# A fourth slot for activated expert tiles in a selective-scan and mixture-of-experts layer

## The chip, the cores and the metric

One core of a Trainium2 chip runs the whole kernel. The metric is the device time of one execution in microseconds (us); lower is better. All data are float32.

## What is computed

The input x is 4 sequences of 1024 rows of 128 features. Two blocks follow each other, each with a layer norm ahead of it and a residual around it:

```python
x = x + attn(layernorm(x))       # selective scan with 16 states, per sequence
x = x + ffn(layernorm(x))        # shared expert + 8 routed experts, the best 2 of each row

# attn
x_dbl = x @ W_x;  delta = softplus(x_dbl[..., :64] @ W_dt + b_dt);  B, C = the rest
y = selective_scan(x, delta, -exp(A_log), B, C, D)
out = y @ W_out + b_out
# ffn, hidden width 64 for each expert
shared  = silu(X @ sW1 + sb1) @ sW2 + sb2
gates   = top2(sqrt(softplus(X @ routing_W + expert_bias)))      # 0 for the other experts
routed  = sum_e gates[e] * (silu(X @ rW1[e] + rb1[e]) @ rW2[e] + rb2[e])
```

## The kernel before, in words

The 4096 rows are cut into 8 units (v = 0 to 7) of 512 rows, four tiles of 128. The scan's decays make everything but the last 256 rows of each sequence contribute only its direct term, so units 0 to 5 need just a matmul with the centred output weights (attn_out), and the tail (units 6 and 7) gets the real scan, in four classes of states with windows of 192, 112, 56 and 32 rows. A flag tested at the end starts a general branch if that shortcut doesn't hold; with these inputs it isn't run.

Each unit then goes through the feed-forward block. In order: attn_out(u) on TensorE (L920, L923), residual1 on VectorE (L1199, L1204), norms on VectorE and GpSimd (L1141, L1145, L420, L422), scale2 on ScalarE (L636), turn2 on TensorE (transposes, L876), evac2, the copy out of PSUM (L615 on ScalarE, L1215 on VectorE), router (L953) and up(v,k) for k = 0 to 4 (L964): the hidden layer in five matmuls, each k holding two experts, k = 4 the shared one. silu(v,k) on ScalarE (L645) writes the activated tile to gt in SBUF. gate(v,h) on VectorE (L1378) multiplies it with gates that are spread over the partitions; down(v) on TensorE (L979) contracts it with w2 in 40 matmuls; residual2 (L1383, L1391) adds and SP stores (L345).

The gates travel through memory: gate_rows (L326) writes them out, widen(v) on the SP queue reads them back spread over partitions in eight loads (L335) and, with a ninth (L339), puts the rows for the experts' second biases into gt. One row of ones, filled once at L544, serves the shared bias. choose, exponents, softplus and roots make the gates of a round of two or three units.

gt has SLOTS slots, and unit v uses slot v % SLOTS. A slot is free once the down matmuls of the unit that had it are done. f_dn counts downs, and before(v) is v for the eight units, so silu(v) waits until down(v-3) is done:

```python
past(act, f_dn, before(v - 2) if v >= SLOTS else 0)      # L643; L338 is the same on SP
```

An engine runs its instructions in the written order of its block. Around the change these orders are:

```text
TensorE : ... up(4,0) down(1) up(4,1) up(4,2) up(4,3) turn2(5) up(4,4) router(5) up(5,0) up(5,1)
          turn_gates(1) up(5,2) down(2) up(5,3) up(5,4) attn_out(6) attn_out(7) down(3) turn2(6) up(6,0) ...
ScalarE : ... scale2(5) silu(4,0) skip(0) silu(4,1) silu(4,2) skip(1) evac2(5) weight(2) exponents(1)
          roots(1) silu(4,3) gates_out(1) silu(4,4) weight(3) silu(5,0) silu(5,1) scale2(6) silu(5,2) ...
```

up(v,k) goes to one of three PSUM banks in turn and waits until the silu three before it is done (f_silu). attn_out(6) waits until the four sum_class steps on VectorE (L1303, L1319) have put the scan's result into yT.

Other buffers that the change touches: mask, ones with a zero at each sequence's end, read by the backward scans that make tsu (L1238), of which only the first half is ever indexed; tw, the step times x (L499), read by scan_inputs (L1276); tab, the logarithms that end in the step sizes tdl (L1234); average and dwout, read by the first matmuls, which centre weights (L992 to L997); yo, the two output buffers, of which index 1 is first stored to by residual2(1); gbc, used by the general branch alone.

Of the kernel before, what the change touches and what calls it, by code (L numbers as in the profile page):

```python
# [11 lines left out]
P = 128  # L12
# [12 lines left out]
TAIL = 256  # L25

B, L, DM, R, N, E, H = 4, 1024, 128, 64, 16, 8, 64
T = L // P
# [9 lines left out]
EB = P // H  # L38
KX = H + E + 1
SEG = TAIL + 1  # L40
SLOTS = 3
FEATS = 4

ROUNDS = ((0, 1, 2), (3, 4, 5), (6, 7), (8, 9, 10), (11, 12, 13), (14, 15))
# [9 lines left out]
def build(nc, x, xT, w_first, w_ffn, w_attn, w_low, w_down, out):  # L54
# [11 lines left out]
    with ctx:  # L66
        def sb(name, shape, dt=F32):
            return ctx.enter_context(nc.sbuf_tensor(name, shape, dt))

        def sem(name):  # L70
            return ctx.enter_context(nc.semaphore(name))

        def sems(names):
            return [sem(n) for n in names.split()]
# [2 lines left out]


        ident = sb("ident", [P, P])
        average = sb("average", [P, P])  # L80
        first = sb("first", [P, sum(n for _, n in W_FIRST)])
        ffn = sb("ffn", [P, sum(n for _, n in W_FFN)])
        attn = sb("attn", [P, sum(n for _, n in W_ATTN)])
# [12 lines left out]
        wx, bdt, alog = columns(attn, W_ATTN)  # L96
        raw = ffn[:, 0:(E + 1) * H + E]
        ramp = sb("ramp", [P, E])
        mask = sb("mask", [P, B * SEG])
        wstate = sb("wstate", [P, 2 * N])  # L100
        wcomb = sb("wcomb", [P, P])
        dwout = sb("dwout", [P, P])
        cwout = sb("cwout", [P, P])
        centred = sb("centred", [P, (E + 1) * H + E])
        w1, rwT = centred[:, 0:(E + 1) * H], centred[:, (E + 1) * H:]
# [18 lines left out]
        tab = sb("tab", [P, B, TAIL])  # L124
        tdl = sb("tdl", [P, B, SEG])
        tsu = sb("tsu", [P, B, SEG])
        tw = sb("tw", [P, B, TAIL])
        rows = sb("rows", [2 * N, B, TAIL])
        yT = sb("yT", [P, B, TAIL])
        gprod = sb("gprod", [P, len(CLASSES), B])  # L130
# [6 lines left out]
        fc = sb("fc", [P, total])  # L137
# [27 lines left out]
        gTs = sb("gTs", [E * ROUND, P])  # L165
        gt = sb("gt", [P, SLOTS, NK, HT])
        gwide = sb("gwide", [P, 2, NB, HT])
        yo = sb("yo", [P, 2, TH, P])
        gates_row = nc.dram_tensor("gates_row", [2 * U, E, HT], F32).ap()

        def cut(t, at, n):
            return t[:, at:at + n]

        def tiles(v):
            return v.rearrange("p (t q) -> p t q", q=P)

        def per_seq(v):
            return v.rearrange("p (b w) -> p b w", b=B)


        tex = per_seq(cut(fa, 0, B * TAIL))
        txn = tiles(cut(fv, 0, TB * P))
        xT1 = cut(fs, 0, UA * HT).rearrange("p (u n) -> p u n", u=UA)
# [10 lines left out]
        gst = sb("gst", [P, T, 6])  # L194
        gmv = sb("gmv", [P, T, 2])
        grs = sb("grs", [P, T])
        gbc = sb("gbc", [P, T, 2 * N])
        gbn = sb("gbn", [P, 2, T])
        gan = sb("gan", [P, 1])

# [32 lines left out]
        f_up, f_silu, f_g, f_dn, f_out, f_row = sems("f_up f_silu f_g f_dn f_out f_row")  # L233
        f_wide = [[sem(f"f_wide{h}_{k}") for k in range(NB // 2)] for h in range(2)]
        f_rows = [sem(f"f_rows{s}") for s in range(SLOTS)]
        waited = sem("waited")
# [6 lines left out]
        def past(eng, semaphore, count):  # L243

            if not (isinstance(count, int) and count <= 0):
                eng.wait_ge(semaphore, count)
# [12 lines left out]
        def before(v):  # L259

            return v + v // U
# [42 lines left out]
        def _(sp):  # L304
# [25 lines left out]
            def widen(v):  # L330

                past(sp, f_g, 2 * (v - 1))
                for e in range(E):
                    i = H * (e % EB)
                    sp.dma_start(gwide[i:i + H, v % 2, e // EB, :],  # L335
                                 gates_row[v, e:e + 1, :].to_broadcast([H, HT]))\
                      .then_inc(f_wide[v % 2][e // (2 * EB)], 16)
                past(sp, f_dn, before(v - 2) if v >= SLOTS else 0)  # L338
                sp.dma_start(gt[H:H + E, v % SLOTS, NB, :], gates_row[v]).then_inc(f_rows[v % SLOTS], 16)  # L339

            def store(v):
# [32 lines left out]

            gate_rows(0)
            widen(0)
            states_to_rows()
            widen(1)
            spread_C(0)
            spread_B(0)  # L380
            store(0)
            spread_C(1)
            spread_B(1)
            widen(2)
            spread_B(2)
            spread_C(3)
# [214 lines left out]
        def _(act):  # L601
# [38 lines left out]
            def silu(v, k):  # L640
                j = NK * v + k
                act.wait_ge(f_up, j + 1)
                past(act, f_dn, before(v - 2) if v >= SLOTS else 0)  # L643
                n = P if k < NB else H
                act.activation(gt[0:n, v % SLOTS, k, :], bank[0:n, 2 + j % 3, :], ACT.Silu,  # L645
                               bias=b1[0:n, k:k + 1]).then_inc(f_silu, 1)

            def silus(v):
                for k in range(NK):
                    silu(v, k)  # L650
# [93 lines left out]
            evac2(0)  # L744
            to_silu()
            silu(0, 0)
            evac2(1)
            scale2(2)
            silu(0, 1)
            silu(0, 2)  # L750
            silu(0, 3)
# [848 lines left out]
```

## Time and profile before

| what | us |
|---|---|
| median of 3 runs | 150.8 (150.12 to 152.55) |
| profiled execution, its own time | 150.86 |
| span of its trace | 149.0 |
| TensorE matmul busy | 112.5 (75%) |
| VectorE busy | 104.9 (70%) |
| ScalarE busy | 76.1 (51%) |
| GpSimd busy | 54.6 (37%) |

The span runs from the first to the last instruction of the trace; the run's own time is 1.86 us more than it. Times of rows are counted from the span's start. Busy shares are averages over the whole span: the engines take turns at being the one that the others wait for, so the rows that matter are those of the places where the slot is waited for.

### The profile page before, as it was taken

The numbers are of one execution on the slowest core, as the hardware profiler recorded it, in microseconds if no ns is written. First come the engines' busy times: TensorE is split into PE (matmuls) and PEld (weight loads), VectorE is DVE, ScalarE is ACT, GpSimd is POOL, SyncE is SP. The second block draws the span as 40 slices with busy tenths as digits, with TensorE's granted clock in tenths as the row PEclk, the third lists the DMA queues.
The fourth block names the chain that finished last, engine by engine and source line by source line (L and its number), as shares of the span: only waits on it lengthen the run. The fifth ranks groups of instructions, "written<-read, shape, count | busy, mean of one in ns | idle before, by whom it ended". The sixth has DMA issues, their size and how long they took to land.

```text
span 149.0 us, 2062 instructions
## 1 busy us (share of the span) xinstructions
PE 112.5 (75%) x588; PEld 76.5 (51%) x588; DVE 104.9 (70%) x276; ACT 76.1 (51%) x137; POOL 54.6 (37%) x95
## 2 busy tenths in 40 slices
PE   0297399996878779079995069957959999969780
PEld 0176263651342755055942027916937949539780
DVE  0559899585953999997979999999985830263420
ACT  2410779587799899944097632030089482330000
POOL 6595689977137499742003300000330400000000
PEclk9999999999999999856999655999999999995998
DMA  4999000000045376279976704664364021656121
GB/s 96 387 387 354 2 0 2 0 0 0 18 145 192 81 199 226 73 154 274 257 166 126 115 7 92 224 186 152 94 190 147 7 70 34 199 193 223 43 80 42
DMA packets 17776, 19.51 MB, mean 131 GB/s; under 512 B 2784, under 2 KB 11296, under 8 KB 17760
## 3 DMA queue, kind: packets, MB, share of 16 engines
q1 hardware_dynamic: 17248, 18.76, 43.6%
q10 hardware_dynamic: 512, 0.56, 1.6%
q8 instruction: 7, 0.11, 0.3%
q14 instruction: 9, 0.07, 0.2%
HBM read 16.88 MB, written 2.43 MB: 130 GB/s over the span
## 4 chain that ended last, share of the span: by engine, by line
PE 37%; DVE 29%; DMA 10%; issue 7%; SPq 5%; ACT 5%; POOL 3%; DVEq 0%; ACTq 0%; POOLq 0%
PE bank L964 14%; PE bank L979 13%; DVE gt L1378 6%; SPq L335 5%; PE bank L953 5%; DMA gwide<-gates_row 4%; DVE gprod L1258 3%; DVE fv L1283 3%; DMA gates_row<-gTs 3%; DMA xa<-in_x 2%; DVE st L1141 2%; DVE fv L1303 2%; PE bank L876 2%; ACT xn L636 2%; DVE fs L1290 2%
## 5 line engine op out<-in xcount | busy, mean ns | idle before, releaser
L964 PE MATMUL bank<-xT,centred 128*128 128x512 f32 (+1 forms) x80 | 43.8, 657 | 11.5 <-ACT gt L645 8.5
L979 PEld LDWEIGHTS bank<-w,gt 128*128 128x128 f32 (+1 forms) x320 | 40.0, 203 | 9.2 <-issue 3.8
L979 PE MATMUL bank<-w,gt 128*128 128x128 f32 (+1 forms) x320 | 41.3, 289 | 3.5 <-DMA gt<-gates_row 1.4
L645 ACT ACTIVATE gt<-bank,ffn 128x512 f32<-128x512 f32 (+1 forms) x40 | 26.2, 681 | 22.6 <-PE bank L964 11.4
L1378 DVE TENSOR_TENSOR gt<-gt,gwide 128x1024 f32<-128x1024 f32 x16 | 22.0, 1385 | 16.3 <-DMA gwide<-gates_row 16.3
L964 PEld LDWEIGHTS bank<-xT,centred 128*128 128x128 f32 (+1 forms) x80 | 12.8, 190 | 23.9 <-ACT gt L645 14.5
L636 ACT ACTIVATE xn<-ra,rs 128x128 f32<-128x128 f32 x32 | 10.2, 389 | 13.4 <-POOL rs L422 13.4
L420 POOL TENSOR_TENSOR rs<-mv,epsv 128x4 f32<-128x4 f32 x14 | 3.4, 245 | 36.0 <-DVE mv L1145 36.0
L422 POOL TENSOR_TENSOR rs<-rs,mhalf 128x4 f32<-128x4 f32 x14 | 14.9, 1065 | 1.1
L953 PEld LDWEIGHTS bank<-centred,xT 128*128 128x128 f32 x64 | 8.7, 209 | 8.4 <-DVE xT L1215 5.4
L953 PE MATMUL bank<-centred,xT 128*128 128x8 f32 x64 | 8.7, 265 | 4.6 <-DVE xT L1215 4.6
L465 POOL TENSOR_TENSOR ra<-xa,first 128x512 f32<-128x512 f32 x8 | 9.6, 1205 | 0.0
L920 PE MATMUL bank<-cwout,fs 128*128 128x128 f32 x48 | 7.8, 312 | 1.2 <-DVE ra L1199 0.8
L920 PEld LDWEIGHTS bank<-cwout,fs 128*128 128x128 f32 x48 | 6.8, 217 | 3.4 <-issue 3.3
L1283 DVE TENSOR_TENSOR_SCAN fv<-fa,fv 128x896 f32<-128x896 f32 (+2 forms) x4 | 8.3, 2085 | 0.0
L1141 DVE BATCH_NORM_STATS2 st<-xa 128x6 f32<-128x128 f32 x24 | 5.1, 276 | 4.5 <-DMA xa<-in_x 4.5
L1199 DVE SCALAR_TENSOR_TENSOR ra<-bank,rs,ra 128x128 f32<-128x128 f32 x24 | 6.7, 341 | 1.8 <-PE bank L920 1.4
L674 ACT ACT_TABLE_LOAD x6 | 7.7, 1283 | 0.1
L671 ACT ACT_TABLE_LOAD x6 | 7.7, 1283 | 0.1
L479 POOL TENSOR_SCALAR lgr<-lg 128x96 f32<-128x96 f32 (+1 forms) x3 | 1.3, 426 | 16.7 <-DVE lg L1324 16.7
L1141 DVE BATCH_NORM_STATS2 st<-ra 128x6 f32<-128x128 f32 x32 | 6.9, 278 | 0.1
L876 PE MATMUL bank<-ident,xn 128*128 128x128 f32 x32 | 5.0, 280 | 2.1 <-ACT xn L636 2.1
(112 smaller groups left out, 136.8 us busy)
## 6 DMA issues: line engine op xcount, KB each, us to landing
gwide<-gates_row SPq DMA_DIRECT2D x64, 128.0 KB, 3.0
xa<-in_x SPq DMA_DIRECT2D x8, 256.0 KB, 5.9
out<-yo SPq DMA_DIRECT2D x16, 128.0 KB, 2.0
fs<-in_xT SPq DMA_DIRECT2D x6, 256.0 KB, 6.4
fc<-states_row SPq DMA_DIRECT2D x9, 64.0 KB, 3.1
fv<-states_row SPq DMA_DIRECT2D x9, 64.0 KB, 2.8
fc<-states_row SPq DMA_DIRECT2D x2, 224.0 KB, 4.4
fv<-states_row SPq DMA_DIRECT2D x2, 224.0 KB, 6.0
```

The source lines that it names most:

```text
L422: pool.tensor_tensor(rs, rs, mhalf[:, 0:n], ALU.pow).then_inc(ready, 1)
L465: pool.tensor_tensor(unit(ra, u), unit(xa, u), bout[:, :].unsqueeze(1).to_broadcast([P, TH, P]), ALU.add).then_inc(res_init, 1)
L636: op = act.activation(xn2[:, v % 2, t, :], unit(ra, v)[:, t, :], ACT.Copy, scale=rs2[:, v % 2, t:t + 1])
L645: act.activation(gt[0:n, v % SLOTS, k, :], bank[0:n, 2 + j % 3, :], ACT.Silu, bias=b1[0:n, k:k + 1]).then_inc(f_silu, 1)
L876: mm = pe.transpose(bank[:, 0, P * t:P * t + P], tile(t), ident[:, :])
L920: mm = pe.matmul(dst, xT1[:, u, P * t:P * t + P], cwout[:, :], start=True, stop=True)
L953: mm = pe.matmul(bank[:, 7, at + E * t:at + E * t + E], xT2[:, v % FEATS, P * t:P * t + P], rwT, start=True, stop=True)
L964: pe.matmul(bank[0:m, 2 + j % 3, :], w1[:, P * k:P * k + m], xT2[:, v % FEATS, :], start=True, stop=True).then_inc(f_up, 1)
L979: mm = pe.matmul(bank[:, down_bank(v, t), P * t:P * t + P], gt[0:n, v % SLOTS, k, P * t:P * t + P], w2[0:n, k, :], start=(k == order[0]), ...
L1141: q = dve.bn_stats(st[:, slot, t, :], src[:, t, :])
L1283: dve.tensor_tensor_scan(flat(fv, c), flat(fa, c), flat(fv, c), 0.0, ALU.mult, ALU.add)\
L1378: dve.tensor_tensor(g, g, gwide[:, v % 2, ks, :], ALU.mult).then_inc(f_g, 1)
```

## The change

gt gets four slots, so the two waits on f_dn (ScalarE's L643 and SP's L338) ask for the down of four units back in place of three, and the fill of ones is as much longer. To make room, mask is halved to the part that is read, tw becomes another name of tab, average and dwout lie in the second half of yo, and gbc lies in fc. No engine's order changes.

```diff
-SLOTS = 3
+SLOTS = 4
...
-        average = sb("average", [P, P])
...
-        mask = sb("mask", [P, B * SEG])
+        mask = sb("mask", [P, B // 2 * SEG])
...
-        dwout = sb("dwout", [P, P])
...
-        tw = sb("tw", [P, B, TAIL])
...
+        tw = tab
+        average, dwout = yo[:, 1, 0, :], yo[:, 1, 1, :]
...
-        gbc = sb("gbc", [P, T, 2 * N])
+        gbc = cut(fc, L, T * 2 * N).rearrange("p (t n) -> p t n", n=2 * N)
...
-                past(sp, f_dn, before(v - 2) if v >= SLOTS else 0)
+                past(sp, f_dn, before(v - SLOTS + 1) if v >= SLOTS else 0)
...
-                past(act, f_dn, before(v - 2) if v >= SLOTS else 0)
+                past(act, f_dn, before(v - SLOTS + 1) if v >= SLOTS else 0)
```

## Rows read from the trace of the kernel before

**Rows 1.** Waits of all engines: us in total, times, longest us.

```profile
ACT gt L645 <- PE bank L979: 10.9, 2, 6.5
```

**Rows 2.** The page, part 4: the chain's share by engine.

```profile
PE 37%; DVE 29%; DMA 10%; issue 7%; SPq 5%; ACT 5%; POOL 3%; DVEq 0%; ACTq 0%; POOLq 0%
```

**Rows 3.** Timeline of ScalarE: start us, us, what, count, [idle before, releaser].

```profile
68.58 1.26 ACT L636 ACTIVATE xn<-ra,rs 128x128 f32<-128x128 f32 x4
74.28 0.69 ACT L645 ACTIVATE gt<-bank,ffn 128x512 f32<-128x512 f32 x1 [4.44 <-PE bank L979]
...
75.48 1.26 ACT L645 ACTIVATE gt<-bank,ffn 128x512 f32<-128x512 f32 x2
...
77.31 0.58 ACT L615 COPY xT<-bank 128x512 f32<-128x512 f32 x1
...
89.12 1.25 ACT L718 ACTIVATE fs<-fs,logh 128x1152 f32<-128x1152 f32 x1
96.87 1.26 ACT L645 ACTIVATE gt<-bank,ffn 128x512 f32<-128x512 f32 x2 [6.50 <-PE bank L979]
107.75 1.28 ACT L636 ACTIVATE xn<-ra,rs 128x128 f32<-128x128 f32 x4 [9.61 <-POOL rs L422]
```

**Rows 4.** Timeline of TensorE's matmuls, 36 to 149 us.

```profile
57.65 1.96 PE L964 MATMUL bank<-xT,centred 128*128 128x512 f32 x4
...
68.05 1.67 PE L964 MATMUL bank<-xT,centred 128*128 128x512 f32 x2
69.56 4.63 PE L979 MATMUL bank<-w,gt 128*128 128x128 f32 x40
74.02 2.74 PE L964 MATMUL bank<-xT,centred 128*128 128x512 f32 x6
...
86.00 2.07 PE L964 MATMUL bank<-xT,centred 128*128 128x512 f32 x2 [5.85 <-ACT gt L645]
...
91.14 5.63 PE L979 MATMUL bank<-w,gt 128*128 128x128 f32 x40
97.61 2.13 PE L964 MATMUL bank<-xT,centred 128*128 128x512 f32 x4 [0.84 <-ACT gt L645]
101.41 2.05 PE L923 MATMUL bank<-first,yT 128*128 128x128 f32 x16 [1.67 <-DVE yT L1319]
103.36 5.11 PE L979 MATMUL bank<-w,gt 128*128 128x128 f32 x40
```

**Rows 5.** The chain that ended last: start us, us, what.

```profile
76.76 0.44 PE bank L876 x4
...
101.06 0.30 DVE yT L1319
...
108.06 0.98 ACT xn L636 x3
```

**Rows 6.** Timeline of the SP queue, the ninth load of widen(5).

```profile
110.00 0.48 SPq L339 DMA_DIRECT2D gt<-gates_row  x1
```

**Rows 7.** Timeline of GpSimd in the first 22 us.

```profile
1.87 1.37 POOL L544 MEMSET gt<- 32x1536 f32 x1 [0.21 <-POOL logh L539]
4.36 0.34 POOL L516 MEMSET ramp<- 128x1 f32 x8 [1.12 <-DMA first<-in_w_first]
...
18.36 0.95 POOL L519 MEMSET mask<- 128x1028 f32 x1
...
21.07 0.20 POOL L420 TENSOR_TENSOR rs<-mv,epsv 128x4 f32<-128x4 f32 x1 [0.51 <-DVE mv L1145]
```

**Rows 8.** Stretches: length, busy of PE, PEld, DVE, ACT, POOL, clock, DMA.

```profile
62.00:63.00 1.00, 0.00 (x0) 0.00 (x0) 1.00 (x1) 0.99 (x2) 0.50 (x2) 0.76 0.86 254
...
64.17:69.34 5.17, 5.17 (x13) 2.92 (x14) 4.10 (x12) 2.31 (x5) 2.43 (x2) 0.50 0.97 221
...
86.00:93.20 7.20, 6.21 (x15) 3.54 (x16) 7.17 (x9) 1.99 (x3) 0.00 (x0) 0.50 0.27 51
98.90:101.41 2.51, 0.84 (x3) 0.00 (x1) 2.31 (x7) 0.00 (x0) 0.00 (x0) 1.00 0.64 198
```

## The prediction

> **What bounds the kernel now.** The change gives ScalarE a fourth slot to write into, so I looked first for the time that the third slot's shortage costs, and then asked who wants that time. The view of who waited for whom gives the first answer in one row [rows 1]: the activation at L645 waited for the down matmuls of L979 twice, 10.9 us together, 6.5 us the longer. Naively read, that is 7% of the span, to be had for a buffer. Next come the order of time on ScalarE and on TensorE, to find the two places, and then the chain that ended last, to see whether either lies on it. By engine the chain is 37% TensorE, 29% VectorE and only 5% ScalarE [rows 2]; that small share is the first sign that ScalarE's waits are not what the end depends on.
>
> Which waits are the slot's follows from the code. Before, silu(v) needs down(v-3) done; after, down(v-4). So silu(3) loses its wait and silu(4) to silu(7) each wait for one unit less. Silu(3) never stood on it: down(0) is ahead of up(3,0) in TensorE's written order, so it is done before silu(3,0) has an input at all. Silu(6,0) sits behind scale2(7), which needs VectorE's results (ScalarE's wait ending at 107.75 is of that kind [rows 3]), and down(3), which it needed, ends at 103.36 + 5.11 = 108.47 [rows 4], ahead of silu(6,0). Silu(7,0) is released by its own up matmul. There remain silu(4,0) at 74.28, behind 4.44 us of idleness, and silu(5,0) at 96.87, behind 6.50 us [rows 3]: 4.44 + 6.50 = 10.94, the whole of the row in [rows 1].
>
> **Silu(4,0).** It needs up(4,0), whose matmuls run from 68.05 to 69.72, and ScalarE is free from scale2(5) at 68.58 + 1.26 = 69.84 [rows 3, 4]. The slot it reuses was read by down(0), long done. So it moves from 74.28 to about 69.85, 4.4 us earlier, and skip(0) behind it as well. The next one, silu(4,1), needs up(4,1). TensorE's written order puts that behind down(1), which ends at 69.56 + 4.63 = 74.19, so up(4,1) ends near 75.1 [rows 4]. Silu(4,1) thus moves from 75.48 to 75.1, some 0.4 us, and silu(4,2), behind up(4,2) that ends near 76.0, by less. The copy evac2(5) waits for transposes that end at 76.76 + 0.44 = 77.20, and it started at 77.31 [rows 3, 5]. What is left of 4.4 us there is about 0.1 us at most. Does TensorE gain instead? Up(4,3) must find silu(4,0) done, and did, at 74.97; the six matmul rows from 74.02 stand without a wait [rows 4]. After 77.3 ScalarE has weight(2), a table load and the router's exponents, 0.1 us earlier at most, while the chain there is VectorE's own sequence up to the last sum. Worth to the end: 0.
>
> **Silu(5,0) and (5,1).** After weight(3), 89.12 + 1.25 = 90.37, nothing keeps them [rows 3]: up(5,1), the later of the two inputs, is done at 86.00 + 2.07 = 88.07 and down(1) since 74.19 [rows 4]. They move from 96.87 to about 90.4, 6.5 us earlier. Behind them on ScalarE is scale2(6), which starts at 107.75 since it wants norms of VectorE's residual1(6) [rows 3]; ScalarE's idleness moves from before the two silus to after them. The one who waited for them is TensorE: up(5,3) came at 97.61 after 0.84 us idle [rows 4]. In the new order it starts right behind down(2), whose rows end at 91.14 + 5.63 = 96.77, so up(5,3) and (5,4) end at 96.77 + 2.13 = 98.90 in place of 99.74. This 0.84 us is all that the fourth slot hands to another engine. What is late next is attn_out(6), which already waits 1.67 us for yT and starts at 101.41 [rows 4]. The releaser is the last sum_class on VectorE, 101.06 + 0.30 = 101.36 in the chain [rows 5]. VectorE's work up to there (scans, products, sums) waits for no silu of unit 4 or 5: its gate(4) and gate(5) stand behind that sum in its order. So TensorE's wait grows from 1.67 to 2.51 us and attn_out(6) stays at 101.41. Gain at the end: 0.84 - 0.84 = 0. From there on every silu waits for its own up matmul or for scale2, not for a slot.
>
> **The rows loaded by SP.** The load of bias gates into gt (L339) has the same condition, relaxed likewise. It stands in the SP queue behind eight widening loads, which are behind the gates. The one of unit 5 was issued at 110.00, with no wait of its own [rows 6], and needed down(2), done at 96.77; the other seven stand as far from theirs, and no wait for TensorE is in SP's waits. Saved: 0. Nothing is added to the queue.
>
> **Fills on GpSimd.** The fill of ones (L544) covers four slots instead of three: 1536 elements took 1.37 us. The mask's 1028 took 0.95 and fall to 514 [rows 7]. The slope between the two rows is (1.37 - 0.95) / (1536 - 1028) = 0.83 ns an element, so the ones cost 512 x 0.83 = 0.43 us more and the mask 0.43 us less. The ones end at 3.24 and would end at 3.67. Behind them GpSimd waits 1.12 us for the first weights, up to 4.36 [rows 7], which hides the 0.43 with 0.69 to spare; uncovered, it would delay norm1(0) and put up to 0.43 us on the start. The mask's saving pulls the tail's norm forward, but the next norm after it waited 0.51 us for VectorE's statistics of unit 2 and starts at 21.07 either way [rows 7]. VectorE uses the tail's norm only behind those same statistics in its order, so it was ready 0.5 us before it could be used. Both count 0, with +0.43 and -0.43 as ends.
>
> **Shared room.** Averages and scaled output weights lie in yo's second half, first written by residual2(1), while their last readers are the first matmuls of the kernel and one subtraction. Step times x goes into tab, whose last reader (the sum that makes tdl) is already the operation that it waits for. The general branch's buffer moves too, but that branch is not run here. The added waits are none, and the instructions are the same ones at other addresses. No row shows what an address costs; I take 0, as the operations' forms, which the rows' durations follow, are unchanged, with the 0.7 us from the best run (150.12) to the middle one as a bound on either side.
>
> **Sum.** 0 (unit 4) + 0 (unit 5) + 0 (SP) + 0 (fills) + 0 (room). Against the profiled execution, 150.86 us with a span of 149.0, that gives 150.9; its own time is 0.06 over the median of the three runs, so I put the median after at 150.8.
>
> **A rule weighed.** The trace shows 10.94 us of waits for a slot beside a chain that goes through other engines [rows 1, 2]. The Trainium skill (Perfetto Trace Analysis, Optimization Strategy) says that repeated bubbles on the engine that should be saturated can mean too little SBUF for the next tile. By it one would look for a gain from the larger buffer, but its own condition fails: ScalarE is not the saturated engine in either place. What the gain would be if the bubble did count is rival 2.
>
> **Rivals.** 1: the 0.84 us reaches the end. It would need attn_out(6) to be free of VectorE, so the row with 1.67 us of waiting speaks against it; 150.0 us. 2: the two waits are worth what they measure, because something behind them that I take for hidden is late: at most 10.94 us, at least the larger wait's half, so 140 to 147.5, faster. Against it: silu(4,1) is bound by TensorE's order and scale2(6) by VectorE. 3, the slower side: TensorE's clock. It was at its upper level (2.4 GHz) until inside 62:63, having stood idle since 57.65 + 1.96 = 59.61 [rows 4], and ran at its lower (1.2 GHz) for 5.17 us of work from 64.17; a second stretch at the lower level, from 86.00, lasted 7.20 us [rows 8]. The change lengthens the idleness before attn_out(6) from 1.67 us, which the clock withstood, to 2.51 us; the fall in 62:63 came some 2.9 us after the work had ended. If it falls here, attn_out and down(3) run at half rate: 5.17 / 2 = 2.6 us, or 7.20 / 2 = 3.6 us, less the slack of down(3) before the normalised tiles, (108.06 + 0.98) - 108.47 = 0.57 us [rows 4, 5]. That gives +2.0 to +3.0: 152.8 to 153.8 us. It decides if the clock falls before attn_out(6) starts. For it: 2.51 is nearer to 2.9 than to 1.67. Against: in 98.90:101.41 the clock stood at its upper level all along, and afterwards TensorE does the same work around that stretch, only without the small gap ahead of up(5,3). 4: the slot doesn't free silu(4,0) because a bank or the order holds it too; the time is again 150.8.
>
> **How the numbers follow.** Forecast with rival 4: 0.78. Rival 1: 0.08. Rival 2: 0.03. Rival 3: 0.11, of which a third ends at or over the 2% line. The range is from 149.7 (rival 1 less 0.3, some of the bound for addresses) to 152.6 (the slowest of the three runs; most of rival 3 lies outside). This leaves out some 2 in 10. A difference under 2%, 3.0 us, can't be told from none here. Faster by more: rival 2, 0.03. Slower by more: 0.04 from rival 3, and 0.01 for addresses. Within 2%: 0.92.
>
> **What would show each step.** In the profile after: ScalarE's wait for L979 at L645 gone; silu(4,0) near 69.9 and two silus near 90.4; then ScalarE idle some 15 us up to scale2(6). On TensorE no idleness between down(2) and up(5,3), and a wait of about 2.5 us for yT before attn_out(6), which starts within 0.5 us of 101.4. The ones' fill at 1.8 us and the mask's near 0.53, with the wait for the first weights down to 0.7. The granted clock full from 99 to 109. I am wrong if attn_out(6) comes more than a microsecond earlier (the sums on VectorE then did depend on ScalarE), or if the clock falls ahead of down(3).

## The result and the profile after

| | executions | median us | lowest to highest |
|---|---|---|---|
| before | 4 | 150.46 | 150.03 to 152.55 |
| after | 4 | 151.95 | 151.46 to 152.97 |

The medians are 1.49 us apart, which is 1.0%. The ratio is 1.0125, with a 95% interval of 1.0071 to 1.0179. (Ratios and their intervals, here and below, are taken over the executions within 1.5% of their kernel's fastest, here without the 152.55; medians and scatter are of all.) The interval leaves out 1, so by these executions the changed kernel is slower, where no change was forecast; the time itself lies within the range given. The profiled execution of the changed kernel took 151.76 us with a span of 149.8, against 150.86 and 149.0.

First, did the change do what it says? ScalarE's waits in the profile after (us in total, times, longest):

```profile
ACT xn L635 <- POOL rs L421: 19.2, 4, 16.2
ACT gt L644 <- PE bank L963: 17.0, 15, 4.6
```

The wait for L979, now L978, is gone from L644 [rows 1]; what is left there is the wait for each activation's own input (L963). ScalarE's timeline (start, length, what, count, idle time before and its releaser) shows both silus where they were expected, and the idle time moved behind them:

```profile
70.55 0.67 ACT L644 ACTIVATE gt<-bank,ffn 128x512 f32<-128x512 f32 x1
...
78.09 0.59 ACT L614 COPY xT<-bank 128x512 f32<-128x512 f32 x1
...
90.94 1.25 ACT L644 ACTIVATE gt<-bank,ffn 128x512 f32<-128x512 f32 x2
108.44 1.28 ACT L635 ACTIVATE xn<-ra,rs 128x128 f32<-128x128 f32 x4 [16.25 <-POOL rs L421]
```

This profile runs 0.7 to 0.8 us late in this part, so 70.55 answers to 74.28 and 90.94 to 96.87 [rows 3]. TensorE's timeline beside it:

```profile
91.82 5.67 PE L978 MATMUL bank<-w,gt 128*128 128x128 f32 x40
97.32 2.03 PE L963 MATMUL bank<-xT,centred 128*128 128x512 f32 x4
102.09 2.05 PE L922 MATMUL bank<-first,yT 128*128 128x128 f32 x16 [2.75 <-DVE yT L1318]
104.04 5.11 PE L978 MATMUL bank<-w,gt 128*128 128x128 f32 x40
```

The 0.84 us between the down and the next up matmuls is gone, and the wait for yT is 2.75 us where it was 1.67 [rows 4]. All of the gain ended there: behind it attn_out(6) starts 102.09 - 101.41 = 0.68 us late, no less than the rest of this profile. GpSimd's fills came out as sized:

```profile
1.87 1.80 POOL L543 MEMSET gt<- 32x2048 f32 x1 [0.21 <-POOL logh L538]
4.51 0.34 POOL L515 MEMSET ramp<- 128x1 f32 x8 [0.85 <-DMA first<-in_w_first]
...
18.50 0.53 POOL L518 MEMSET mask<- 128x514 f32 x1
```

So where does the time come from? Going back through TensorE's timelines from the late rows, the two profiles part at one place, at 19 us. Before, and then after:

```profile
18.99 1.98 PE L964 MATMUL bank<-xT,centred 128*128 128x512 f32 x4 [2.07 <-ACT xT L615]
20.81 0.60 PE L876 MATMUL bank<-ident,xn 128*128 128x128 f32 x4
```

```profile
19.13 3.54 PE L963 MATMUL bank<-xT,centred 128*128 128x512 f32 x4 [2.07 <-ACT xT L614]
22.51 0.60 PE L875 MATMUL bank<-ident,xn 128*128 128x128 f32 x4
```

The same four matmul rows behind the same pause of 2.07 us take 1.56 us longer. The stretches say why (length, busy time of PE, of its weight loads (PEld), DVE, ACT, POOL, then the granted clock as a share of 2.4 GHz); before, the pause and the work:

```profile
16.93:18.99 2.06, 0.00 (x0) 0.00 (x0) 1.62 (x11) 1.78 (x6) 1.98 (x4) 1.00 0.00 0
18.99:20.97 1.98, 1.98 (x6) 0.97 (x7) 1.91 (x12) 1.94 (x2) 1.49 (x3) 1.00 0.00 0
```

and after:

```profile
17.08:19.13 2.05, 0.00 (x0) 0.00 (x0) 1.61 (x11) 1.78 (x6) 1.97 (x5) 0.94 0.00 0
19.13:22.67 3.54, 3.54 (x6) 1.57 (x7) 3.44 (x21) 1.94 (x2) 2.44 (x5) 0.55 0.00 0
```

TensorE's clock fell to its lower level (1.2 GHz) at the end of the pause in this execution and not in the other: it reads 0.50 from 18.90 to 22.00 us, and the 0.94 and 0.55 are averages over stretches that hold both levels. At 36 us the profile after is 36.49 - 34.84 = 1.65 us late. Part of that comes back at 40 us, where the gates' way to memory took 1.53 us instead of 2.39, in the chains (before, then after):

```profile
38.31 2.39 DMA gates_row<-gTs
```

```profile
39.96 1.53 DMA gates_row<-gTs
```

1.65 - 0.86 = 0.79, which is the lateness up to 80 us, and the last down starts 140.84 - 140.16 = 0.68 us late. The 0.86 is not the fall's doing: of the fourteen of the fifteen profiles listed below whose chain passes this transfer, eleven have 1.52 to 1.54 us, and the 2.39 of the first profile before is one of three long ones (2.31 and 2.42 are the others, both with the fall at 19 us). The diff touches nothing at 19 us but addresses and the length of two fills. The question for the runs was therefore whether the fall belongs to the changed kernel, or to the execution.

### The profile page after: what moved, and what is told of

Read it like the earlier page. It is cut to its first block, busy times and chain, and to the rows that moved or that the text cites. A ratio compares the mean times of both kernels' runs of the same rounds, so it can differ in the third digit from the quotient of the medians.

```text
span 149.8 us, 2057 instructions
## 1 busy us (share of the span) xinstructions
PE 113.8 (76%) x588; PEld 77.4 (52%) x588; DVE 105.1 (70%) x276; ACT 75.9 (51%) x137; POOL 54.4 (36%) x95
## 4 chain that ended last, share of the span: by engine, by line
PE 38%; DVE 30%; DMA 9%; issue 7%; SPq 5%; ACT 5%; POOL 3%; DVEq 0%; ACTq 0%; POOLq 0%
PE bank L963 15%; PE bank L978 13%; DVE gt L1377 6%; SPq L334 5%; PE bank L952 5%; DMA gwide<-gates_row 4%; DVE gprod L1257 3%; DVE fv L1282 3%; DMA xa<-in_x 3%; DVE st L1140 2%; DMA gates_row<-gTs 2%; DVE fv L1302 2%; PE bank L875 2%; ACT xn L635 2%; DVE fs L1289 2%
## 5 line engine op out<-in xcount | busy, mean ns | idle before, releaser
L963 PE MATMUL bank<-xT,centred 128*128 128x512 f32 (+1 forms) x80 | 45.2, 677 | 10.5 <-ACT gt L644 7.6
L978 PEld LDWEIGHTS bank<-w,gt 128*128 128x128 f32 (+1 forms) x320 | 40.0, 204 | 8.5 <-issue 4.2
L978 PE MATMUL bank<-w,gt 128*128 128x128 f32 (+1 forms) x320 | 41.3, 289 | 2.9 <-DVE gt L1377 1.3
L644 ACT ACTIVATE gt<-bank,ffn 128x512 f32<-128x512 f32 (+1 forms) x40 | 26.3, 680 | 17.3 <-PE bank L963 17.0
L963 PEld LDWEIGHTS bank<-xT,centred 128*128 128x128 f32 (+1 forms) x80 | 13.3, 197 | 23.3 <-ACT gt L644 12.6
L421 POOL TENSOR_TENSOR rs<-rs,mhalf 128x4 f32<-128x4 f32 x14 | 15.8, 1129 | 1.1
L464 POOL TENSOR_TENSOR ra<-xa,first 128x512 f32<-128x512 f32 x8 | 8.7, 1092 | 0.0
L875 PEld LDWEIGHTS bank<-ident,xn 128*128 128x128 f32 x32 | 3.9, 147 | 5.8 <-issue 3.0
```

The source lines that it names most:

```text
L421: pool.tensor_tensor(rs, rs, mhalf[:, 0:n], ALU.pow).then_inc(ready, 1)
L464: pool.tensor_tensor(unit(ra, u), unit(xa, u), bout[:, :].unsqueeze(1).to_broadcast([P, TH, P]), ALU.add).then_inc(res_init, 1)
L963: pe.matmul(bank[0:m, 2 + j % 3, :], w1[:, P * k:P * k + m], xT2[:, v % FEATS, :], start=True, stop=True).then_inc(f_up, 1)
L978: mm = pe.matmul(bank[:, down_bank(v, t), P * t:P * t + P], gt[0:n, v % SLOTS, k, P * t:P * t + P], w2[0:n, k, :], start=(k == order[0]), ...
```

## The experiments

**1. The two kernels again, and each half of the change alone.** No edit for the first two. The third keeps the shared room and goes back to three slots, the fourth keeps four slots and waits for the downs that the kernel before waits for, on ScalarE and, in the same way, in widen on SP:

```diff
-SLOTS = 4
+SLOTS = 3
```

```diff
-                past(act, f_dn, before(v - SLOTS + 1) if v >= SLOTS else 0)
+                past(act, f_dn, before(v - 2) if v >= 3 else 0)
...
```

> The changed kernel once more. Theory A (chance: the clock of TensorE falls in some executions in its pause at 17 to 19 us, whatever the kernel, which cost 1.56 us on the four up matmul rows of the profiled one): the ratio to the kernel before comes out anywhere between 1.000 and 1.012, most likely near 1.005, and a new profile has an even chance to show those rows at 1.98 us again. Theory B (the change causes it): ratio 1.010 to 1.015 again and the fall at about 19 us in the profile again.

> The kernel before once more, against itself: how far two equal kernels come apart, and whether its own executions show the fall at 17 to 19 us. Theory A: ratio within 0.995 to 1.005, single times scattered from 150 to 152.6, and a profile that may show the fall. Theory B: ratio 1.000, times near 150 to 151, and no fall near 19 us.

> Three slots as before, with mask, step times x and centring matrices sharing room as in the change. Theory A: same as the other two, within 0.995 to 1.010 like them. Theory B, if sharing or the moved addresses cause it: ratio 1.010 or more; if the fourth slot causes it: 1.000.

> Four slots and shared room, but the two waits on the downs as strict as before. Silu of unit 4 and of unit 5 wait again, 4.4 and 6.5 us. Theory A: like the changed kernel, within 1.000 to 1.010. Theory B: 1.010 to 1.015 if the longer fill or the addresses cause it; 1.000 if the freed waits do (more rest of TensorE ahead of the tail's output matmuls).

All ran in turn with the kernel before, 12 executions each against 35.

| kernel | median us | lowest to highest | ratio | interval |
|---|---|---|---|---|
| before, for comparison | 151.97 | 148.45 to 158.26 | | |
| changed | 151.06 | 148.44 to 158.42 | 1.0003 | 0.9921 to 1.0084 |
| before once more | 151.07 | 148.53 to 153.13 | 0.9938 | 0.9881 to 0.9996 |
| room alone, three slots | 151.8 | 149.0 to 155.75 | 0.9979 | 0.9909 to 1.0048 |
| four slots, older waits | 151.41 | 148.79 to 157.83 | 0.9959 | 0.9882 to 1.0035 |

The 1.25% did not come back. The kernel before, against itself, came out 0.6% apart with an interval that just leaves out 1, and one kernel alone reaches from 148.45 to 158.26; I had expected equal code within 0.995 to 1.005 and 150 to 152.6 us. Four slots with the older waits came out at 0.9959, where both theories had 1.000 or more. The intervals are 0.6 to 0.8% to either side, so a real effect of some tenths of a per cent would not show. The mean granted clock goes with these times, though executions of one clock still lie up to 2.5 us apart. The 47 executions of the kernel before, by their mean clock, with the 12 of the changed one:

| mean granted clock | before: count, mean us | changed: count, mean us |
|---|---|---|
| 0.940 and over | 3, 148.9 | 3, 149.3 |
| 0.924 to 0.931 | 22, 150.3 | 4, 150.9 |
| 0.914 to 0.921 | 17, 153.0 | 2, 152.6 |
| 0.911 and under | 5, 156.4 | 3, 155.3 |

The fall at 19 us is not bound to the fourth slot either. The up matmuls behind the same pause in the profile of room alone, with three slots, have it, and those of four slots with the older waits do not:

```profile
18.70 3.56 PE L963 MATMUL bank<-xT,centred 128*128 128x512 f32 x4 [2.07 <-ACT xT L614]
```

```profile
18.27 1.98 PE L963 MATMUL bank<-xT,centred 128*128 128x512 f32 x4 [2.07 <-ACT xT L614]
```

Up to here the fall stood in 3 of the 4 profiles with shared room, and in neither of the two of the kernel before; more profiles follow below. Could four executions against four mislead so far? Drawing two sets of four from the 47 of the kernel before, again and again, the second set's median lies 1.49 us or more above the first's in 20% of the draws, and the two lie that far apart one way or the other in twice as many.

**2. One more profile of the kernel before**, no edit.

> The kernel before, one more profile. Theory A: an even chance that the clock falls at about 18 to 19 us and the four up matmul rows there take 3.5 us instead of 1.98. Theory B: no fall there.

156.31 us, mean clock 0.901. At 19 us the clock stayed up, one of the two even outcomes, but it fell somewhere else. The stretches and TensorE's timeline of this profile:

```profile
110.00:111.00 1.00, 1.00 (x2) 0.49 (x3) 1.00 (x2) 0.99 (x4) 0.00 (x0) 0.62 0.86 259
111.00:117.40 6.40, 6.40 (x25) 4.80 (x23) 1.81 (x2) 3.42 (x5) 0.00 (x0) 0.50 0.17 51
```

```profile
108.46 0.66 PE L876 MATMUL bank<-ident,xn 128*128 128x128 f32 x4 [0.62 <-ACT xn L636]
110.00 1.87 PE L964 MATMUL bank<-xT,centred 128*128 128x512 f32 x2 [0.88 <-DVE xT L1215]
...
119.24 5.23 PE L979 MATMUL bank<-w,gt 128*128 128x128 f32 x40
...
137.69 4.06 PE L979 MATMUL bank<-w,gt 128*128 128x128 f32 x34 [0.52 <-DVE gt L1378]
143.78 6.36 PE L979 MATMUL bank<-w,gt 128*128 128x128 f32 x40 [2.04 <-DVE yo L1383]
```

In the first profile the same rows were

```profile
109.08 0.66 PE L876 MATMUL bank<-ident,xn 128*128 128x128 f32 x4 [0.62 <-ACT xn L636]
...
115.64 4.63 PE L979 MATMUL bank<-w,gt 128*128 128x128 f32 x40
...
133.69 5.69 PE L979 MATMUL bank<-w,gt 128*128 128x128 f32 x34 [0.54 <-DVE gt L1378]
140.16 4.73 PE L979 MATMUL bank<-w,gt 128*128 128x128 f32 x40 [0.78 <-DVE yo L1383]
```

From unit 6's transposes to down(4) it is 119.24 - 108.46 = 10.78 us; in the first profile it was 115.64 - 109.08 = 6.56. That one fall cost 4.2 us. At the end both profiles have a fall of 1.63 us. In the first it stands in the 34 matmuls of down(6) (5.69 us instead of 4.06) and in this one in the last down (6.36 instead of 4.73). The place matters: in down(6) it is mostly hidden behind the wait for VectorE's yo, and from the start of the 34 matmuls to the end of the last down it is 144.89 - 133.69 = 11.20 us against 150.14 - 137.69 = 12.45. The code is the same to the letter, and 4.2 + 1.25 account for the 5.5 us by which its span is longer (154.5 against 149.0), bar some tenths.

**3. Is the fall at 19 us as likely without the change?** Counting that profile it was 3 of 4 with shared room and 0 of 3 without, so the same two kernels were profiled four times more each, again with no edit.

> A further profile of the kernel before. So far the clock fell at 19 us in 0 of 3 profiles of it and in 3 of 4 of the kernels with shared room. Chance alone: 2 or 3 falls at 19 us in 4 such looks. If the shared room or addresses make the fall: none.

> A further profile of the changed kernel. Chance alone: 1 to 3 falls at 19 us in 4 such looks, no more than in the kernel before. If the shared room or addresses make the fall: 3 or 4 of 4.

> As the look before it at the kernel before: with chance alone some of the four fall at 19 us; if the change makes the fall, none.

> As the look before it at the changed kernel: with chance alone about half of the four fall at 19 us; if the change makes the fall, nearly all.

> As the looks at the kernel before ahead of it: with chance alone some of the four fall at 19 us; if the change makes the fall, none.

> As the looks at the changed kernel ahead of it: with chance alone about half of the four fall at 19 us; if the change makes the fall, nearly all.

> As the looks at the kernel before ahead of it: some falls at 19 us by chance, none if the change makes them.

> As the looks at the changed kernel ahead of it: about half with a fall at 19 us by chance, nearly all if the change makes them.

The kernel before has it too. Its first up matmuls in two of the new profiles, in TensorE's timeline:

```profile
19.05 3.67 PE L964 MATMUL bank<-xT,centred 128*128 128x512 f32 x4 [2.06 <-ACT xT L615]
```

```profile
19.32 3.42 PE L964 MATMUL bank<-xT,centred 128*128 128x512 f32 x4 [2.07 <-ACT xT L615]
```

All fifteen profiles, as span (and a 19 where the clock fell at 19 us, a T where the fall at the end stands in the last down, which then takes 6.36 us instead of 4.73; in all others it stands in down(6)):

| kernel | spans, us |
|---|---|
| before | 149.0; 149.3 T; 154.5 T and 110 us; 151.0 19 T; 150.8 19 T; 151.8 19 T; 148.7 |
| changed | 149.8 19; 150.2 19 T; 150.5 19; 150.3 19; 150.6 T; 148.4 T |
| room alone | 151.2 19 T |
| four slots, older waits | 148.4 T |

The fall at 19 us stands in 3 of 7 profiles of the kernel before and in 4 of 6 of the changed one (5 of 8 with shared room). The first comparison's two profiles happened to be one without any of the two and one with the first.

The fifteen profiles also price the fall. From the start of the first up row to the 34 matmuls of down(6) the eight with the fall at 19 us take 115.5 us in the mean (114.7 to 116.2), and those without it 113.9 (113.5 to 114.7), leaving out the one that lost 4.2 us at 110: 1.6 us, all of what is lost at 19 us. The 0.7 us that was left at the end of the first pair is the fall less the long transfer of the other profile. Behind that point the profiles with a T take 12.3 to 13.5 us up to the end of the last down, and those without 11.20.

The mean clock tells them apart as well: 0.913 to 0.921 in the eight profiles with the fall, 0.924 to 0.932 in the others (0.901 in the one with a fall at 110). Three of the changed kernel's first four executions have 0.921 or less (0.916, 0.916, 0.921). Of all its 12 in the repetition 5 do, and 22 of the 47 of the kernel before: by this sign, a rough one since other falls lower the mean clock too, the fall is no more frequent with the change. Nor are the times of these last profiles longer with it: taken side by side, it was 152.34 and 152.14 us with the change against 152.80 and 152.65 without, and on another chip 152.39 and 150.32 against 153.65 and 150.54. (One more execution of the kernel before ran beside each four, without a profile: 158.27 and 148.73.)

**4. Taking the pauses away.** If falls of the clock scatter the times, then matmuls whose results nobody reads, put where TensorE pauses, must narrow the scatter, in both kernels alike. Each is 384 columns wide, reads identity and loaded weights, and writes to a bank free at the time. The first kernel has only the spin(2) behind turn2(0); the other two have all of these, and one more ahead of k = NB and of k = 2 in down(6):

```diff
+            def spin(n, k=7):
+                if k == 5:
+                    pe.wait_ge(s_x1, UA)
+                for _ in range(n):
+                    pe.matmul(bank[:, k, 128:512], ident[:, :], ffn[:, 0:384], start=True, stop=True)
...
             turn2(0)
+            spin(2)
             up(0, 0, 1)
...
             up(3, 2, 3)
+            spin(6)
             router(4)
...
-            up(5, 0, 1)
+            up(5, 0)
+            spin(8, 5)
+            up(5, 1)
...
             up(5, 3, 4)
+            spin(2, 5)
             attn_out(6)
...
             down(6)
+            spin(2)
             down_last(7)
```

> The kernel before with two idle-time matmuls of 384 columns (about 0.65 us each, result never read) in TensorE's pause at 17 to 19 us. Theory A (the clock falls there by chance in some executions of every kernel): no fall near 19 us in the profile, the first up matmuls in 1.98 us; the median 0.3 to 1.0 us under the kernel before, and its best executions the same as before's best. Theory B (the fall belongs to the changed kernel alone): no difference from before, 0.997 to 1.003.

> The kernel before with such matmuls in every longer pause of TensorE (2 at 17 us, 6 at 60, 8 at 80, 2 at 100, 4 in the last two downs). If the clock's falls are what spreads the executions over 148 to 158 us: mean granted clock 0.97 or more, the spread under 2 us, and a time below before's best, 145 to 148 us, ratio 0.96 to 0.98. If the spread has another cause (transfers, launch), the spread stays at several us, and the ratio lies between 0.98 and 1.01, since the added matmuls can delay real ones by some tenths.

> The changed kernel with the same matmuls added. Theory A: equal to the kernel before with them within 0.3%, since with the clock's chance removed the fourth slot is still worth nothing at the end. If the fourth slot costs or gives something that the clock's scatter has hidden so far, it shows here as a difference of the two over 0.3%.

| kernel | median us | over 152 us | mean clock, median of the executions | ratio | interval |
|---|---|---|---|---|---|
| before, for comparison | 151.23 | 10 of 29 | 0.924 | | |
| before, 2 at the start | 150.29 | 1 of 12 | 0.942 | 1.0031 | 0.9983 to 1.008 |
| before, all pauses | 149.64 | 1 of 12 | 0.976 | 0.9968 | 0.992 to 1.0016 |
| changed, all pauses | 149.40 | 0 of 12 | 0.975 | 0.996 | 0.9915 to 1.0005 |

With two matmuls in the first pause its rows read

```profile
16.53 1.46 PE L1018 MATMUL bank<-ffn,ident 128*128 128x384 f32 x4
18.77 1.98 PE L964 MATMUL bank<-xT,centred 128*128 128x512 f32 x4 [0.78 <-ACT xT L615]
```

and the clock is 1.00 throughout 14 to 24 us; 1 of 12 executions is over 152 where 10 of the 29 of the kernel before are. The median fell by 0.9 us, as expected, though the ratio (1.0031) shows nothing of it. For the fuller ones the clock came out as expected (0.97 or more), but the times (149.6 and 149.4, expected 145 to 148) did not, and the spread was to be under 2 us: it is 1.65 us for the changed kernel, and 5.65 for the kernel before, 2.69 without one execution of 154.12. The best execution (148.47) is little better than the best of the kernel before in the same set (148.78). Why the higher clock brings no lower best time is not shown; that VectorE sets the pace in those places and that the added matmuls delay real ones are both possible. Changed against before, both filled: 149.40 / 149.64 = 0.998, resampled interval 0.994 to 1.004.

**5. Still more of them**: 10 in place of 8, 4 in place of the last 2, one before and one behind the transpose of gates and turn2(6) each.

> The kernel before with still more idle-time matmuls: 10 in place of 8 in the pause at 80 us, one each side of the transpose of gates there, one each side of turn2(6) at 108 us, and 4 in place of 2 ahead of the last down. If the falls that were left (84.5 to 91.9 us in the profiled one with fewer) and the ones at 110 us, seen in one profile of the kernel before, still cost: no rows below full clock after 80 us, spread under 1 us, median 147.5 to 149, ratio about 0.98. If the added matmuls delay real ones by as much as they save: 149 to 150 as with fewer.

> The same additions in the changed kernel. Theory A (the fourth slot is worth nothing at the end, and the clock's chance made the first comparison): within 0.3% of the kernel before with them. If the slot matters once the clock doesn't scatter the times: over 0.3% apart, faster since TensorE's 0.84 us ahead of the tail's output matmuls could then reach the end.

150.05 us (148.92 to 150.81) and 150.50 us (148.83 to 152.16), against 151.38 for the kernel before; ratios 0.9995 (0.995 to 1.004) and 1.0023 (0.997 to 1.0077). Changed against before: 150.50 / 150.05 = 1.003, resampled interval 0.9998 to 1.005. Both spreads are small, the scatter of the 12 is 0.5 and 0.8 us, but the median went up, not to the expected 147.5 to 149, and the spreads are 1.9 and 3.3 us where under 1 was expected. The profiles show one cost, the pause ahead of the tail's output matmuls: the ups of unit 5 ran at the upper clock and ended early, TensorE then waited longer for VectorE, and there the clock fell. Three slots, then four:

```profile
99.92 3.49 PE L923 MATMUL bank<-first,yT 128*128 128x128 f32 x16 [2.43 <-DVE yT L1337]
```

```profile
99.30 3.18 PE L922 MATMUL bank<-first,yT 128*128 128x128 f32 x16 [3.54 <-DVE yT L1336]
```

The sixteen matmuls take 3.49 and 3.18 us in place of 2.05. The fourth slot makes that wait 1.1 us longer here as in the plain kernels (2.75 against 1.67), and the clock fell with either length. In the plain kernels it never fell there: the sixteen matmuls take 2.05 us in all fifteen profiles, six of them with the changed kernel's wait of 2.58 to 2.75 us.

The least median of any kernel, that of the changed kernel with all pauses filled (149.40), is 1.2% under that of the kernel before in the same set, mostly through executions over 152 us that no longer occur. Its ratio (0.996, interval to 1.0005) does not show that a typical good execution is faster.

## Why the prediction came out as it did

- **Silu(4,0)** at 69.9, 4.4 us earlier, with nothing of it left by evac2(5): right. It started at 70.55, which in this later profile is 3.7 us earlier; evac2(5) is at 78.09, as late as the rest.
- **Silu(5,0) and (5,1)**, 6.5 us earlier, ScalarE's idleness moved behind them: right, 16.25 us idle before scale2(6) and 90.94 as the start.
- **TensorE's 0.84 us** swallowed by the wait for yT: right. The wait grew by 2.75 - 1.67 = 1.08, and not 0.84: the up row now overlaps the down's last matmuls by 0.17 (97.49 against 97.32) and is 0.10 shorter. Attn_out(6) came at 102.09 and not within 0.5 us of 101.4, by the lateness of 0.68 us that the whole profile has there.
- **Fills**: 0.43 us more and less were priced; 1.80 - 1.37 = 0.43 and 0.95 - 0.53 = 0.42 were measured, and the cover of 1.12 us shrank to 0.85, since the weights landed 0.15 later in this execution. Right, as is SP's part: the load of unit 5 was issued at 110.51, with the rest of the profile, and SP again waits for no matmul.
- **Shared room**, 0 with 0.7 us on either side: room alone came out at 0.998 (0.991 to 1.005), so no cost was found.
- **Rival 2** fell: both waits are gone and attn_out(6) is no earlier. **Rival 1** fell as well: in each of the eight profiles of the changed kernel, filled or not, TensorE still waits 1.65 to 3.54 us for yT. The times alone would not decide it: the filled pairs are 0.2 and 0.3% apart with opposite signs, and 0.84 us is 0.6%, at the edge of one of their intervals.
- **Rival 3** named TensorE's clock, which is where the difference of the profiled pair came from, but not by its path: in none of the six plain profiles of the changed kernel did the longer wait for yT lose the clock. In the first of them it was at its upper level through the wait of 2.74 us and all of down(3):

```profile
99.35:102.09 2.74, 0.00 (x0) 0.00 (x0) 2.54 (x7) 0.00 (x0) 0.00 (x0) 1.00 0.74 197
102.09:109.15 7.06, 6.92 (x56) 6.48 (x56) 6.99 (x17) 0.71 (x3) 1.24 (x2) 1.00 0.38 120
```

It fell at 19 us, behind a pause that the change doesn't touch. I had taken the clock from one profile as a property of the kernel [rows 8] and its falls as placed by the rows; in other executions of the same code it also falls at 19 us, at 110, or under the last down instead of the one before it, at 1.6 to 4.2 us each where it happens.

- **Rival 4** fell: nothing else held silu(4,0).

**The step that failed** is the clock's term. The sum took it as 0 from one profiled execution, and "How the numbers follow" let it differ only in rival 3, at one place (99 to 109 us) and through the change. In the measured pair it was not 0: one fall at 19 us, 1.56 us where it happens and about as much later on over all profiles, which comes and goes with the execution. With it the forecast left out the scatter between executions: it allowed 0.7 us on either side, from three runs, where 47 executions of the same kernel range over 9.8 us. The terms of the edits themselves were right as far as 12 executions against 35, and the rows, can tell. That the 1.49 us between the medians is such a scatter is argued from the draws (20%), from the repetition (1.0003) and from the mean clocks (0.916, 0.932 and 0.921 in the three executions without a profile), not shown for each execution; the other executions of the kernel before in that comparison have no clock on record. That the fall at 19 us can come without the change is shown (3 of 7 profiles of the kernel before); whether the change makes it a little more likely (4 of 6) is open, and no time or mean clock here says so. What decides in an execution whether the clock falls there is open too. That the measured 151.95 us lay within the range was not foresight: the range's upper end was the slowest of three runs, a piece of the scatter that the sum put at 0.

## What to carry to other kernels

A wait for a buffer is worth what the next engine can do with its end: here 10.9 us of it became 0.84 us on TensorE and 0 behind a sum on VectorE, and writing the engines' orders down side by side was enough to see it. Before explaining a difference of 1% or so, run the kernel before against itself, and read the mean granted clock of each execution: if equal code comes out 0.6% apart, four executions can't carry the verdict. If a profile after is late, find the first row at which the two part; here it was at 19 us, 50 us ahead of the first wait that the change took away. And take a price from more than one pair: here a chance transfer hid half of the fall's.

## What the runs showed of the hardware

- The clock's falls differ between executions of the same code. The pause of 2.07 us at 17 to 19 us kept the upper level in 7 of 15 profiles and lost it in 8; the same four rows of 512-column matmuls then took 2.91 to 3.67 us instead of 1.98.
- A fall costs by what sets the pace there: 1.6 us at 19 us, 4.2 us at 110 us, where TensorE has the chain. All fifteen profiles have one in the last two downs, which makes the matmuls 1.63 us longer; in down(6) the wait for VectorE hides it (11.20 us for the stretch, as against 11.23 in the profile with two added matmuls at the start, which has no fall there), in the last down the stretch takes 12.3 to 13.5 us.
- Unread matmuls in the pauses raise the mean granted clock from 0.924 to 0.975 and take the scatter of 12 executions from 2.2 us (29 of the kernel before) to 0.6 (changed) and 1.5 (before). More of them (0.988) gained nothing further.
